# A graph network kernel on eight cores: the step sequences of all engines and the banks of the results laid out anew

### Which function is being tuned?

```python
def _L0(x, adj):   # 8 heads of 16
    scores = einsum('bhqd,bhkd->bhqk', q, k) / sqrt(16) + log(adj + 1e-06)
    return softmax(scores) @ v @ Wo.T + bo
def _L1(x, adj):   # 5 steps of a GRU
    A = (adj != 0); h = x
    for l in range(5):
        m = h @ weight[l]
        agg = einsum('bij,bid->bjd', A, m)
        h = gru_cell(agg, h)   # r, z by sigmoid, n by tanh
    return h * mask
def _L2(x, adj):   # D^-1/2 adj D^-1/2 (x W.T + b), degrees without the diagonal
def _L3(x, adj):
    return relu(((1 + eps) * x + adj @ x) @ W1 + b1) @ W2 + b2
x = _layernorm(x + _L0(x, adj))
x = _layernorm(x + _L1(x, adj))
x = _layernorm(x + _L2(x, adj))
x = _layernorm(x + _L3(x, adj))
```

### What was edited?

Only the order of the words in the five lists of `SCHEDULE` and the lists of `BANKS` differ. Every step still exists once, on the same engine, with the same instructions and operands, except for the bank that it writes or reads. The semaphores' meaning is the same. Shown are parts of each list.

The loads (SyncE): the first adjacency comes before the GRU's weights, and group 3's `x` and turned adjacency come last.

```diff
-        load_gru_weights:0 load_adj:0 load_group:2 load_group:1 load_turned:2 load_adj:1 load_tail_weights:0
-        load_group:3 load_turned:3 load_adj:2 load_adj:3 turn_state:0.1 turn_state:1.1 turn_state:0.2 turn_state:2.1
+        load_adj:0 load_gru_weights:0 load_adj:1 load_turned:2 load_group:1 load_adj:2 load_tail_weights:0
+        load_group:2 load_turned:3 load_adj:3 load_group:3 turn_state:0.1 turn_state:1.1 turn_state:0.2 turn_state:2.1
...
```

GpSimd, the beginning:

```diff
-        make_one_rows:0 make_consts:0 make_blank:0 make_blank:0.1 first_residual:0 weigh_in_place:0.0
-        weigh_in_place:0.1 without_diagonal:0 weigh_in_place:0.2 weigh_in_place:0.3 first_residual:1 first_residual:2
...
+        make_one_rows:0 make_blank:0 make_consts:0 make_blank:0.1 without_diagonal:0 weigh_in_place:0.0
+        weigh_in_place:0.1 weigh_in_place:0.2 first_residual:0 without_diagonal:1 weigh_in_place:0.3 first_residual:1
...
```

ScalarE, the beginning, and where the first layer norm of group 0 (`norm0:0`) stands, ahead of the exps of group 2 instead of behind them:

```diff
-        queries:0.0 queries:0.1 values:0 values:1 raise_adj:0 queries:1.0 keys:1.0 exps:0.0 exps:0.1 exps:0.2 exps:0.3
...
-        queries:3.0 values:3 keys:3.0 exps:2.4 exps:2.5 exps:2.6 exps:2.7 high_weights:0 attended:1 keys:3.1 norm0:0
-        attended:1.1 first_rows_high:0 norm0:0.1 first_state:0 heads_out:2.0 first_state:0.1 first_rows_high:0.1
...
+        queries:0.0 queries:0.1 values:0 exps:0.0 exps:0.1 queries:1.0 exps:0.2 keys:1.0 exps:0.3 values:1 raise_adj:0
...
+        exps:1.3 keys:2.0 heads_out:0.1 exps:1.4 exps:1.5 exps:1.6 exps:1.7 attended:0 values:2 raise_adj:2
+        attended:0.1 queries:2.1 keys:2.1 norm0:0 queries:3.0 heads_out:1.0 first_state:0 first_rows_high:0 norm0:0.1
+        heads_out:1.1 exps:2.0 exps:2.1 exps:2.2 exps:2.3 first_rows_high:0.1 keys:3.0 exps:2.4 exps:2.5 exps:2.6
...
```

VectorE, the beginning, where the first `maxes` move ahead of `keys:0.1` and of constants:

```diff
-        make_warm_tile:0 make_ones:0 make_ones:0.1 make_ones_row:0 make_ident16:0 keys:0.0 keys:0.1 maxes:0.0
-        maxes:0.1 maxes:0.2 maxes:0.3 maxes:0.4 maxes:0.5 maxes:0.6 maxes:0.7 lower_queries:0.0 lower_queries:0.1
...
+        make_warm_tile:0 keys:0.0 make_ones:0 maxes:0.0 maxes:0.1 maxes:0.2 maxes:0.3 keys:0.1 lower_queries:0.0
+        make_ones:0.1 maxes:0.4 maxes:0.5 maxes:0.6 maxes:0.7 lower_queries:0.1 weigh:0.0 connected:0 weigh:0.1
...
```

TensorE, the beginning (the first scores after two projections instead of four), the last GRU steps, and the end:

```diff
-        warm_up:0 project:0.0 project:0.1 project:0.2 project:0.3 query_rows:0.0 query_rows:0.1 project_values:0
-        turn_maxima:0.0 project_values:1 project:1.0 turn_maxima:0.1 project:1.1 key_rows:0.0 query_rows:1.0
...
-        hidden_z:0.4 hidden_n:3.2 hidden_r:0.4 input_r:3.2 input_z:3.2 input_n:3.2 hidden_r:2.3 hidden_z:2.3
-        neighbours:2.3 hidden_n:2.3 neighbours:0.4 hidden_n:0.4 input_r:2.3 input_z:2.3 input_n:2.3 input_r:0.4
-        neighbours:1.4 hidden_n:1.4 input_z:0.4 input_n:0.4 neighbours:3.3 hidden_z:3.3 hidden_r:1.4 input_r:1.4
-        hidden_z:1.4 input_z:1.4 input_n:1.4 turn_last:0 hidden_n:3.3 hidden_r:3.3 hidden_r:2.4 input_r:3.3
-        input_z:3.3 hidden_z:2.4 input_n:3.3 neighbours:2.4 hidden_n:2.4 turn_last:1 turn_second:0 second_dense:0
...
-        second_dense:3 first_dense:2 first_dense:2.1 second_dense:3.1 second_sums:3 last_dense:2 second_sums:3.1
-        warm_up:0.1 last_sums:3 warm_up:0.2 first_dense:3 first_dense:3.1 warm_up:0.3 last_dense:3 last_sums:3.1
-        warm_up:0.4 first_dense:3.2 first_dense:3.3 warm_up:0.5 last_dense:3.1
...
+        warm_up:0 project:0.0 project:0.1 query_rows:0.0 project:0.2 project:0.3 project_values:0 turn_maxima:0.0
+        query_rows:0.1 key_rows:0.0 project:1.0 project:1.1 turn_maxima:0.1 project_values:1 query_rows:1.0
+        project:1.2 project:1.3 key_rows:0.1 input_product:0 turn_maxima:1.0 attend:0.0 query_rows:1.1
...
+        neighbours:3.2 hidden_z:1.3 input_z:1.3 input_n:1.3 hidden_n:3.2 input_r:3.2 neighbours:0.4 hidden_n:0.4
+        hidden_z:3.2 input_z:3.2 input_n:3.2 hidden_r:0.4 input_r:0.4 neighbours:2.3 hidden_z:0.4 input_z:0.4
+        input_n:0.4 hidden_r:2.3 hidden_n:2.3 input_r:2.3 hidden_z:2.3 input_z:2.3 turn_last:0 input_n:2.3
+        neighbours:1.4 hidden_n:1.4 hidden_r:1.4 hidden_z:1.4 input_r:1.4 input_z:1.4 hidden_z:3.3 input_n:1.4
+        neighbours:3.3 hidden_r:3.3 hidden_n:3.3 input_r:3.3 input_z:3.3 turn_last:1 input_n:3.3 hidden_r:2.4
+        turn_second:0 second_dense:0 neighbours:2.4 hidden_n:2.4 hidden_z:2.4 second_sums:0 input_r:2.4 input_z:2.4
...
+        second_sums:3 second_dense:3.1 last_dense:2 second_sums:3.1 warm_up:0.1 last_sums:3 warm_up:0.2 first_dense:3
+        first_dense:3.1 warm_up:0.3 last_dense:3 last_sums:3.1 warm_up:0.4 first_dense:3.2 first_dense:3.3 warm_up:0.5
+        last_dense:3.1
     """,
...
```

The banks, one list of the eight before and what follows it after:

```diff
-    qk:0 qk:0.3 s:0.4 st:0.2 s:1.7 o:0.1 st:1.5 s:2 s:2.7 st:2 wm:0 qk:3.1 s:3.2 m:3 ob:2.1 st:3.1 oT:2 y:2 st:3.4 h:1
-    o:3.1 z:0.1 h0:3 z:2 z:3 i:0.2 h:1.2 z:0.3 r:0.4 i:0.4 z:1.4 hT:1 hT:2 hid:0.1 y3:0 x2T:2 h2:2 d2:2
+    warm:0 qk:0 s:0.1 v:0 st:0.1 s:1.1 st:0.4 o:0 win:0.2 win:0.3 m:1.1 st:1.4 s:2.2 o:1 st:2.1 st:2.5 s:3 v:3 m:3
+    h0:1 i:0 oT:2.1 y:2.1 h:0.1 r:1.1 agg:3 r:3 i:3 r:1.2 i:1.2 i:3.1 h:2.2 h:1.3 agg:0.4 i:3.2 h:3.3 r:2.4 agg:3.4
+    hid:0
...
```

More of the change, by code:

```diff
@@ L62 @@
[L62 to L66, removed]
@@ new lines @@
+        weigh_in_place:0.1 weigh_in_place:0.2 first_residual:0 without_diagonal:1 weigh_in_place:0.3 first_residual:1
+        weigh_in_place:1.0 inverse_root_degree:0 first_residual:2 weigh_in_place:1.1 with_own_state:0
+        without_diagonal:2 weigh_in_place:1.2 weigh_in_place:1.3 inverse_deviation:0 without_diagonal:3
+        inverse_deviation:0.4 weigh_in_place:2.0 weigh_in_place:2.1 inverse_root_degree:1 weigh_in_place:2.2
+        weigh_in_place:2.3 state_low:0.0 inverse_deviation:1 inverse_deviation:1.4 state_low:1.0 weigh_in_place:3.0
@@ new lines @@
+        weigh_in_place:3.1 state_low:0.1 inverse_deviation:2 weigh_in_place:3.2 weigh_in_place:3.3
+        inverse_deviation:2.4 state_low:1.1 first_residual:3 state_low:2.0 inverse_deviation:3 state_low:0.2
+        inverse_deviation:3.4 inverse_root_degree:2 state_low:3.0 state_low:2.1 scale_rows:0 with_own_state:1
+        state_low:1.2 state_low:3.1 state_low:0.3 with_own_state:2 state_low:2.2 state_low:1.3 with_own_state:3
+        state_low:3.2 state_low:0.4 scale_rows:1 scale_rows:2 state_low:2.3 state_low:1.4 state_low:3.3
@@ L73 @@
-        inverse_deviation:3.3 inverse_deviation:3.7
+        inverse_deviation:2.3 centre:2 last_norm:2 last_residual:3 inverse_deviation:3.6 inverse_deviation:3.3
+        last_residual:3.1 inverse_deviation:3.7
     """,
     "scalar": """
-        queries:0.0 queries:0.1 values:0 values:1 raise_adj:0 queries:1.0 keys:1.0 exps:0.0 exps:0.1 exps:0.2 exps:0.3
-        queries:1.1 input_weights:0 keys:1.1 exps:0.4 exps:0.5 exps:0.6 exps:0.7 input_weights:0.1 raise_adj:1
-        heads_out:0.0 raise_adj:2 input_weights:0.2 input_weights:0.3 input_weights:0.4 exps:1.0 exps:1.1 exps:1.2
@@ L84 @@
[L84 to L88, removed]
@@ new lines @@
+        keys:1.1 exps:0.4 queries:1.1 exps:0.5 exps:0.6 exps:0.7 input_weights:0 heads_out:0.0 raise_adj:1
+        input_weights:0.1 input_weights:0.2 exps:1.0 input_weights:0.3 exps:1.1 exps:1.2 queries:2.0 input_weights:0.4
+        exps:1.3 keys:2.0 heads_out:0.1 exps:1.4 exps:1.5 exps:1.6 exps:1.7 attended:0 values:2 raise_adj:2
+        attended:0.1 queries:2.1 keys:2.1 norm0:0 queries:3.0 heads_out:1.0 first_state:0 first_rows_high:0 norm0:0.1
+        heads_out:1.1 exps:2.0 exps:2.1 exps:2.2 exps:2.3 first_rows_high:0.1 keys:3.0 exps:2.4 exps:2.5 exps:2.6
@@ new lines @@
+        exps:2.7 high_weights:0 attended:1 first_state:0.1 queries:3.1 state_high:0 attended:1.1 heads_out:2.0
+        sums_high:0 keys:3.1 heads_out:2.1 raise_adj:3 values:3 norm0:1 hidden_half:0 reset_gate:0 norm0:1.1
+        first_state:1 first_rows_high:1 update_gate:0 first_state:1.1 first_rows_high:1.1 state_high:1 attended:2
+        candidate:0 exps:3.0 exps:3.1 attended:2.1 exps:3.2 sums_high:1 state_high:0.1 exps:3.3 hidden_half:1
+        reset_gate:1 update_gate:1 exps:3.4 exps:3.5 exps:3.6 exps:3.7 heads_out:3.0 candidate:1 sums_high:0.1 norm0:2
@@ new lines @@
+        hidden_half:0.1 heads_out:3.1 state_high:1.1 first_state:2 norm0:2.1 reset_gate:0.1 first_rows_high:2
+        first_rows_high:2.1 first_state:2.1 attended:3 update_gate:0.1 state_high:2 candidate:0.1 attended:3.1
+        sums_high:2 sums_high:1.1 hidden_half:1.1 state_high:0.2 norm0:3 hidden_half:2 first_rows_high:3 reset_gate:2
+        update_gate:2 norm0:3.1 first_state:3 candidate:2 first_rows_high:3.1 first_state:3.1 reset_gate:1.1
+        sums_high:0.2 state_high:3 state_high:2.1 update_gate:1.1 sums_high:3 hidden_half:0.2 candidate:1.1
@@ new lines @@
+        reset_gate:0.2 hidden_half:3 reset_gate:3 state_high:1.2 update_gate:3 sums_high:2.1 candidate:3
+        hidden_half:2.1 update_gate:0.2 candidate:0.2 state_high:3.1 reset_gate:2.1 sums_high:1.2 update_gate:2.1
+        hidden_half:1.2 state_high:0.3 reset_gate:1.2 candidate:2.1 update_gate:1.2 sums_high:3.1 state_high:2.2
```

(106 more changed lines are left out.)

102 lines of the change are left out of this document (7 added, 95 removed).

### Where does the old version spend its time?

How to read it: one execution, slowest core, us unless ns; L and a number is a source line. 1 busy time by engine, 2 the same in 40 slices (tenths; PEclk the granted TensorE clock), 3 DMA queues, 4 the chain that set the end, 5 groups by cost and what they waited for, 6 DMA issues and landing times.

```text
span 222.3 us, 4995 instructions; the slowest of 8 cores (219.3 to 222.3 us)
## 1 busy us (share of the span) xinstructions
PE 198.0 (89%) x1733; PEld 120.9 (54%) x1733; DVE 184.1 (83%) x473; ACT 148.8 (67%) x274; POOL 99.3 (45%) x107
## 2 busy tenths in 40 slices
PE   7989997999979899899979999989978897879870
PEld 2475755877654755545434454445445565577350
DVE  6295997997999979969897789979997789895753
ACT  2237887266959788999887797888773769452220
POOL 6024899735434997334222304330213125567641
PEclk9999999999999999999999999999995999999998
DMA  5699801000000020201253422422200200101011
GB/s 74 97 290 233 297 24 47 6 3 3 0 1 3 3 47 0 50 15 33 47 52 61 81 50 47 94 55 42 47 1 2 48 0 0 47 6 47 0 48 46
DMA packets 20807, 11.40 MB, mean 51 GB/s; under 512 B 17328, under 2 KB 17968, under 8 KB 20784
## 3 DMA queue, kind: packets, MB, share of 16 engines
q1 hardware_dynamic: 20784, 11.09, 22.1%
HBM read 5.85 MB, written 1.05 MB: 31 GB/s over the span
## 4 chain that ended last, share of the span: by engine, by line
PE 48%; DVE 21%; ACT 16%; issue 8%; DMA 5%; POOL 1%; POOLq 0%; DVEq 0%; SPq 0%; ACTq 0%
PE bank L1296 14%; PE bank L1177 7%; PE bank L1232 6%; PE bank L1216 5%; PE bank L1172 3%; ACT x L757 3%; PE bank L1391 3%; DVE bank L1078 3%; DMA hn<-h 2%; PE bank L1383 2%; DVE bank L1064 2%; DVE hn L1056 2%; DMA xT<-in_x_T 2%; DVE kept L1070 2%; PE bank L1341 2%
## 5 line engine op out<-in xcount | busy, mean ns | idle before, releaser
L665 POOL TENSOR_TENSOR h<-hT,h 128x512 f16<-128x512 f32 x20 | 23.1, 1159 | 52.9 <-ACT h L792 52.9
L1296 PE MATMUL bank<-h,w_hh 128*128 128x512 f16 x180 | 44.5, 379 | 1.0 <-DVE hT L1084 0.6
L1296 PE MATMUL bank<-agg,w_in 128*128 128x512 f16 x180 | 44.6, 387 | 0.0
L608 POOL TENSOR_TENSOR rstd<-var_eps,power 128x2 f32<-128x2 f32 (+1 forms) x23 | 18.9, 825 | 37.4 <-DVE var_eps L1006 37.4
L1296 PEld LDWEIGHTS bank<-agg,w_in 128*128 128x128 f16 x180 | 17.4, 100 | 21.8 <-issue 3.4
L1296 PEld LDWEIGHTS bank<-h,w_hh 128*128 128x128 f16 x180 | 16.1, 98 | 18.3 <-DVE hn L1056 1.3
L950 DVE TENSOR_REDUCE maxima<-bank 128x4 f32<-128x512 f32 x32 | 20.0, 684 | 4.5 <-PE bank L1232 3.2
L660 POOL TENSOR_TENSOR e<-e,adj_eps 128x512 f32<-128x512 f32 x16 | 20.2, 1278 | 6.9 <-ACT e L740 4.3
L757 ACT ACTIVATE x<-x,shift,rstd 128x128 f32<-128x128 f32 x40 | 17.0, 487 | 6.0 <-DVE shift L1013 5.9
L1056 DVE SCALAR_TENSOR_TENSOR hn<-t_r,bank 128x512 f32<-128x512 f32 x20 | 13.7, 683 | 7.2 <-ACT t_r L810 7.2
L810 ACT ACTIVATE t_r<-bank,b_half,half_unscale 128x512 f32<-128x512 f32 x20 | 15.6, 778 | 4.8 <-PE bank L1296 4.7
(11 more groups left out here) (120 smaller groups left out, 403.5 us busy)
## 6 DMA issues: line engine op xcount, KB each, us to landing
xT<-in_x_T SPq DMA_DIRECT2D x4, 256.0 KB, 6.4
x<-in_x SPq DMA_DIRECT2D x4, 256.0 KB, 9.5
adjT<-in_adj_T SPq DMA_DIRECT2D x4, 256.0 KB, 11.2
adj<-in_adj SPq DMA_DIRECT2D x4, 256.0 KB, 6.8
out<-x SPq DMA_DIRECT2D x3, 256.0 KB, 2.5
w_tail<-in_tail SPq DMA_DIRECT2D x1, 457.5 KB, 12.4
w_gru<-in_gru SPq DMA_DIRECT2D x1, 387.0 KB, 7.7
w_l<-in_L_weight_T SPq DMA_DIRECT2D x1, 320.0 KB, 6.9
```

Of the source, the lines that this page charges most:

```text
L608: pool.tensor_tensor(rstd[n][t][:, gs], var_eps[n][t][:, gs], power[:, gs], ALU.pow).then_inc(done, 1)
L665: pool.tensor_tensor(h16[t % LANES][:, 1, cols], hT[t][:, cols], h16[t % LANES][:, 0, cols], ALU.subtract).then_inc(hlo_sb[t], 1)
L1296: ins = pe.matmul(dst[:, 0:CW], w(a)[:, cols], state(b), start=(start and n == 0), stop=(stop and n == 2))
```

### How long did it take before?

| | before |
|---|---|
| median of 3 runs | 224.82 us (222.94 to 225.12) |
| the profiled execution | 224.14 us, span of its slowest core 222.3 us |
| spans of the 8 cores | 219.3 to 222.3 us, granted clock 0.98 to 0.995 of full speed |
| PE busy | 198.0 us (89%) |
| DVE busy | 184.1 us (83%) |
| ACT busy | 148.8 us (67%) |
| POOL busy | 99.3 us (45%) |
| chain that ended last | PE 48%, DVE 21%, ACT 16%, issue 8%, DMA 5%, POOL 1% |

### What did the forecast say?

No single engine was taken to bound the kernel: TensorE busy 198.0 of 222.3 us, VectorE 184.1, the last chain crossing between them. 224.8 - 1.5 (start) - 1.5 (middle) - 0.6 (clock) = 221.2 us, range 216.5 to 226.0.

### Did it help?

Faster: a run takes 3.3% less time than it did.

The kernel after takes 216.9 us (median of 4 runs, 216.36 to 217.36 us and one of 225.99), beside 223.88 us of the kernel before in the same comparison. The 225.99 us fell in a slower state of the chip, with one half of the cores at a granted clock of 0.93, and the ratios here leave such runs out. The ratio is 0.9674, with a 95% interval of 0.9622 to 0.9726. On the recorded 224.82 us that is 7.3 us less; gains and losses beside a ratio are all worked out in this way, as a share of 224.82 us. The forecast was 221.2 us, with 216.5 to 226.0 as its range: the way and the range held, but the gain came out twice as large as forecast.

What follows compares the result with a forecast made beforehand.

Steps and rivals of the forecast that it cites:

- Only the idle gaps can change: Whole kernel: the work stays as it is, with TensorE busy 198.0 of 222.3 us and VectorE 184.1; only idle gaps shrink.
- 1.5 us at the start: Before the first scores: half of eight projection matmuls, about 1.8 us, leave the path to VectorE's first maxima; 1.5 us kept.
- 1.5 us from the weave in the middle: Stretches 60-80, 80-100 and 160-180 us: rewoven GRU steps win back 1.5 of the 7.2 us that TensorE idles.
- The norm of group 0 ahead of group 2's exps: ScalarE, middle: group 0's first norm no longer stands behind group 2's exps; counted within the middle's 1.5 us.
- 0.6 us from TensorE's clock: GRU matmuls at 170.59 us, mean granted clock 0.83: the new order may move that dip, for about 0.6 us.
- Nothing behind group 3's last neighbours step: End of the kernel: the order there is almost the same, so no gain was counted.
- The rival, new waits at the heads of the lists: Late banks or turned states grow the three stretches' gaps by 3.6 us: about 227 us; slower by over 1%: 0.13.

### Why was the prediction wrong in size?

The forecast was a gain of 3.6 us: 1.5 at the start, 1.5 in the middle and 0.6 from TensorE's clock. Measured were 7.3 us.

The main cause, as measured: from 35 us on the new order makes the engines wait less for each other, and its stretches gain more together than apart. With the new order up to 68 us alone the kernel took 0.991 of the time before (2.0 us less), up to 114 us 0.9772 (5.1 us less), and throughout 0.9674 (7.3 us less). With the old order put back up to 69 us only, or from 68 to 116 us only, or from 114 us only, 5.6, 4.2 or 2.2 us of the 7.3 were lost. These three add up to more than the whole, and the new order up to 68 us alone and from 69 us alone gave 2.0 and 1.7 us, together less than the whole. Some of that is the making of the kernels mixed from both orders: the first is overstated by 1 to 2 us, because a few GpSimd steps in it were not in the old order, and up to 2 us of the second may be a wait at its seam, where one order is joined to the other. How much of the rest is a lead that the next stretch can't use stays open.

The slowest core of a run is often one with a dip of its clock. The averages of all cores that showed a granted clock of 0.99 or more, over the runs that the ratios use, leave the dips out:

| order | ratio | mean span of these cores, us | spans |
|---|---|---|---|
| before | 1 | 219.8 | 31 |
| new up to 68 us | 0.991 | 217.2 | 12 |
| new from 69 us | 0.9923 | 217.8 | 43 |
| old from 68 to 116 us only | 0.9861 | 216.4 | 26 |
| old from 114 us | 0.9772 | 215.0 | 16 |
| group 0's norm put back | 0.9716 | 214.5 | 27 |
| old up to 35 us | 0.963 | 212.8 | 30 |
| after | 0.9674 | 212.6 | 24 |

The steps keep their order and nearly their size, and 7.2 us of gain are left, so the clock is not the cause of it.

Step by step:

- **Only the idle gaps can change: half right.** The instructions are the same, but the busy times were not. Averaged over the cores the span fell by 7.8 us; TensorE's idle time fell by 4.8 and its busy time by 3.1 us, VectorE's idle time by 4.9 and its busy time by 2.9 us. The forecast put the busy time at nothing. Part of TensorE's is the clock: the three cores before without a dip in mid-run were busy for 195.7 us, the five with one for 197.3. Part of VectorE's are operations that GpSimd had held up, told at the end.
- **1.5 us at the start: wrong, it was 0.** The forecast let four projection matmuls (1.8 us) leave the path to the first maxima and allowed only 0.3 us for the copies that remain on it. The first scores came 0.6 us sooner behind the first projection (3.0 us instead of 3.6), as they now wait for the copy of the keys, 0.76 us of work that the later matmuls had covered. And group 0's later scores, put behind those matmuls, came 1.5 us later. Group 2's first maxima were 0.1 us later than before. With the first 35 us put back to the old order the kernel took 0.963 of the time before, no worse than the full change.
- **1.5 us from the weave in the middle: the term that was mis-sized.** It measured nearly the whole gain: 7.3 us, less what the clock gave, or 7.2 us between cores at full clock. The forecast took 1.5 of the 7.2 us that TensorE idles in three windows (7.1 before rounding) and gave VectorE "little room". In these windows alone TensorE's idle time fell by 4.4 us, and VectorE's room was itself idle time that the order made. Its waits between 115 and 180 us in the kernel before (line waited for, us in total, times, longest) were

```profile
DVE hn L1056 <- ACT t_r L810: 3.6, 3, 1.4
DVE bank L1078 <- ACT hn L823: 1.8, 3, 1.3
DVE x L1112 <- ACT x L757: 1.0, 1, 1.0
```

and in the kernel after

```profile
DVE bank L1080 <- ACT hn L825: 1.6, 5, 0.7
DVE agg L1051 <- ACT agg L799: 1.4, 2, 1.0
...
DVE hn L1058 <- ACT t_r L812: 0.2, 1, 0.2
```

  The wait of the gating for the reset gate (`hn` for `t_r`) falls from 3.6 to 0.2 us. It goes with the order of the last stretch: on all eight cores it is 2.7 us or more in the three kernels whose order from 114 us on is old, and 0.5 us or less in the five where it is new. With that stretch alone put back it was 2.7 us, and 2.2 us of the gain were lost. Group 0 runs ahead in the new order: its fifth new state comes 13.0 us earlier, group 3's 9.3 us. That its layers behind the GRU then give VectorE work beside the other groups' GRU fits the fuller window, but no run moved group 0's last steps alone, so this part is argued, not shown.
- **The norm of group 0 ahead of group 2's exps: right as a mechanism.** Put back alone, the norm, its turning and the first neighbours step made group 0's first new state 2.9 us later, of a lead of 6.3. The other half is the order of the attention and gating steps around it. At the end it cost 0.9 us by the ratios, within the spread of the two, and 2.0 us by the average of the cores' spans (214.6 and 212.6 us).
- **0.6 us from TensorE's clock: right in kind.** In the kernel before, five cores showed a granted clock of 0.95 or 0.97 of 2.4 GHz between 115 and 180 us and the other three 1.00; their spans average 221.0 and 220.1 us. After the change all eight show 1.00 there. Over the nine runs of the kernel before in one comparison, 41 core spans at a clock below 0.99 average 221.5 us and 31 at 0.99 or more 219.8, all of them 220.7. So an estimate of what the dips cost on the average core is 0.9 us. Why the new order has none there is not shown: other mixed kernels had dips in other places.
- **Nothing behind group 3's last neighbours step: nearly right.** The last new state stands 9.3 us earlier and the spans of the same cores are 7.9 us shorter, so the end became 1.4 us longer.
- **The rival, new waits at the heads of the lists: it did not happen, but order can cost as it says.** With only the stretch from 68 to 116 us put back, VectorE's list had the weighing of group 3's probabilities (1.28 us of work) and a sum of degrees (0.68 us) ahead of group 0's update, and a wait of 0.46 us; that group's first new state was 2.7 us later, mostly by others' work and not by a wait. At the seam behind that stretch VectorE then did wait, 2.1 us for ScalarE's copy of the neighbours' sums. In all 4.2 us of the gain were gone at the end. By the Trainium skill, page "TensorE: Matmul & The Clock Gate", section "Architectural detail: the array is 16× 32×32, not 1× 128×128", the queues of ScalarE and VectorE are strictly first in, first out; this trace agrees: the update began at 71.92 us, as the weighing came to its end (72.00 us).

### What carries over to other kernels?

Where several engines are each busy for 80 to 90%, don't cap the gain of a new order by the idle time of the busiest one in a few windows: follow one kind of step through the trace, group by group, and ask which step at the head of a list holds back a chain that others wait for. Judge a new order as a whole: the new order up to 68 us alone gave 2.0 us and from 69 us alone 1.7 us, and both together 7.3 us. Look at cores without a dip of the clock before a small loss is put down to the order. And matmuls that leave a path gain less than their length if a copy had run beside them: of 1.8 us here, 0.6 us reached the first scores and nothing the end.
